# Latent attention with experts on one core: head weight products in groups of four, x normalised on GpSimd

## The chip, the cores and the metric

One core of a Trainium2 chip runs the whole program. The time is device microseconds of one execution, given as the median of the runs; beside it one execution was profiled.

## The reference, cut to what matters

```python
x = h                                        # (4, 512, 256)
xn = layernorm(x)
q_a  = rms_norm(xn @ w_q_a, g_q_a)           # rank 192
q    = (q_a @ w_q_b)                         # 16 heads of 128 plain + 64 rotary columns
kv_a = xn @ w_kv_a                           # 64 latent + 64 rotary columns
kv_nope = rms_norm(kv_a[..., :64], g_kv_a)
kv   = (kv_nope @ w_kv_b)                    # 16 heads of 128 key + 128 value columns
# rotary on q_pe and k_pe; causal softmax(q k^T / sqrt(192)) v; then @ w_o
# experts: softmax(xn @ router_w.T), top 8 of 64, at most 64 tokens an expert,
#   silu(gate) * up, down projection, summed with the normalised router weights
out = x + attention(xn) + experts(xn)
```

## The kernel before, in words

The program is written engine by engine with semaphores; the order on each engine is the order in the code. The 2048 tokens are 16 blocks of 128. `bank` is the PSUM memory, 8 banks of 512 float32 columns.

The stages are these. (1) Layer norm and the first product: VectorE takes `statistics(g)` and `normalise(g)` of four blocks at a time into `ROWS`; TensorE transposes them (`x_t`, L1007), ScalarE empties them (`xt_out`, L513), TensorE multiplies with the joined first weights of 384 columns (`first`, L1015) into banks 2 and 3 in turn, and ScalarE copies the result to `AL` (`first_out`, L517, L518) and sums its squares (L523). `root(g)` (L501) is ScalarE's square root of the variance. VectorE takes for each block the eight largest router logits (L732) and the sum of squares of the latent part (L733), and behind all blocks `match_replace` (L744), which finds the logits outside the top eight. GpSimd does the rotary products of the keys (L375, L378, L381) and scales the query latents (L385).

(2) The weights of the heads are multiplied together ahead of the attention, so that scores and outputs are taken on the 64 latent columns: for each head, `head_t` transposes four pieces of the weights into a bank (L1034 to L1037), ScalarE empties it (`WT`, L545), and `head_products` makes the combined query weights (L1045, L1046, gathered for eight heads in two banks) and the product of value and output weights (L1053, two heads in a bank, L549 the float16 high part on ScalarE, L758 the low part on VectorE). Between these, ScalarE and VectorE do what comes due: `V` (L772), the router's softmax (L777 to L792, L562), the scaled high and low parts of the combined weights (L566, L568, `combined_low`, L753) and the rotary columns of the query weights (L552, L554 and `low_scaled`).

(3) The keys are transposed (L1070) and split in high and low float16 parts (L574, L805), then the query latents (`qa_t`, L1083, L578, L811) and the selection keys of the router (L1092).

(4) The query stage projects and rotates the queries (`project`, L1106, `rotate`, L823). VectorE's first `rotate` waits for the router weights to be written to DRAM (`s_rowsd`), a transfer that SyncE issues behind GpSimd's L395. (5) The attention loop with the experts in it, and (6) the output product. Stages 4 to 6 are not edited.

## Time and profile before

| | |
|---|---|
| runs | 614.57, 614.6, 616.64 us, median 614.6 |
| profiled execution, span | 613.1 us |
| TensorE matmul busy | 577.1 us, 94% |
| VectorE busy | 428.4 us, 70% |
| GpSimd busy | 373.5 us, 61% |
| ScalarE busy | 354.3 us, 58% |

The span is from the first to the last instruction of the profiled execution. Its own time outside the profiler is not recorded; the median of the runs is 1.5 us above the span. Busy shares are averages over stages. The granted clock is that of TensorE, 1.00 for 2.4 GHz and 0.50 for 1.2 GHz.

### The profile page before, as it was taken

To read this page: it belongs to the slowest core of one execution; us is meant where nothing else is said; L and a number is where in the kernel's file an instruction comes from. 1 tells how busy PE (TensorE), PEld (TensorE's weight loads), DVE (VectorE), ACT (ScalarE), POOL (GpSimd) and SP (SyncE) were. 2 spreads that over 40 slices of the span, in tenths; PEclk is the share of its full clock that TensorE was granted. 3 is DMA by queue.
4 is the path that set the end of the run, shared out by engine and by line. 5 is a ranking of instruction groups with operands and counts; after the bars stand their busy time and mean duration, and the time that the engine had idled before them with its cause. 6 is when DMAs were issued, how large, how long until landed. Compare 5 with 4: busy or idle time off the path is not lost.

```text
span 613.1 us, 15737 instructions
## 1 busy us (share of the span) xinstructions
PE 577.1 (94%) x4698; PEld 395.2 (64%) x4698; DVE 428.4 (70%) x1172; ACT 354.3 (58%) x1118; POOL 373.5 (61%) x669
## 2 busy tenths in 40 slices
PE   3979998999899699999999999999999999998996
PEld 2645565555555577767777677777776777766885
DVE  6665366989899577777787786877878778776111
ACT  2852455766657567666666666666766666665000
POOL 0047014988879756766757667567676675765464
PEclk9995569999999899999999999999999999999999
DMA  8991040000000323333423333333333332320774
GB/s 294 233 384 67 1 111 1 2 1 1 0 0 4 66 44 70 98 78 70 98 69 96 76 73 85 74 96 66 71 94 77 92 71 69 98 40 11 195 220 144
DMA packets 62996, 52.68 MB, mean 86 GB/s; under 512 B 15600, under 2 KB 61552, under 8 KB 62704
## 3 DMA queue, kind: packets, MB, share of 16 engines
q1 hardware_dynamic: 55824, 42.36, 24.0%
q0 software_dynamic: 6144, 9.44, 9.3%
q10 hardware_dynamic: 992, 0.43, 0.3%
q8 instruction: 19, 0.31, 0.2%
q14 instruction: 17, 0.14, 0.1%
HBM read 38.86 MB, written 13.34 MB: 85 GB/s over the span
## 4 chain that ended last, share of the span: by engine, by line
PE 63%; DVE 3%; POOL 2%; DMA 1%; issue 1%; ACT 0%; SPq 0%; DVEq 0%; POOLq 0%
PE psum L1168 14%; PE psum L1157 13%; PE psum L1247 7%; PE psum L1138 7%; PE psum L1139 6%; PE psum L1140 6%; PE psum L1188 3%; PE psum L1141 2%; PE psum L1181 2%; PE psum L1198 2%; PE psum L1193 1%; DVE queries L830 1%; DMA first_by_slot<-first_tokens 1%; POOL work L421 1%; DVE work L823 0%
## 5 line engine op out<-in xcount | busy, mean ns | idle before, releaser
L421 POOL TENSOR_SCALAR work<-work,small 128x512 f32<-128x512 f32 (+3 forms) x224 | 132.8, 653 | 0.0
L614 ACT ACTIVATE work<-psum,small 128x512 f32<-128x512 f32 (+3 forms) x256 | 131.8, 524 | 0.5 <-DVE small L895 0.5
L401 POOL TENSOR_TENSOR small<-constants 1x1 f32<-1x1 f32 x192 | 55.1, 287 | 110.2 <-DVE small L901 108.0
L895 DVE TENSOR_REDUCE small<-psum 128x2 f32<-128x1024 f32 (+3 forms) x128 | 105.2, 822 | 11.7 <-PE psum L1141 9.6
L1157 PE MATMUL psum<-constants,work 128*128 128x128 f32 x640 | 102.0, 282 | 0.8 <-POOL work L421 0.5
L1168 PE MATMUL psum<-work,values 128*64 128x128 f32 x1280 | 98.1, 283 | 0.4 <-DVE queries L918 0.4
L622 ACT ACTIVATE work<-psum 128x512 f32<-128x512 f32 (+3 forms) x128 | 56.2, 439 | 67.2 <-PE psum L1157 67.2
L1157 PEld LDWEIGHTS psum<-constants,work 128*128 128x128 f32 x640 | 70.0, 142 | 19.3 <-POOL work L421 8.8
L1106 PE MATMUL psum<-work 128*128 128x512 f16 x320 | 79.4, 379 | 1.6 <-DVE work L811 1.6
L1168 PEld LDWEIGHTS psum<-work,values 128*64 128x64 f32 x1280 | 67.3, 136 | 20.6 <-issue 16.7
L1138 PE MATMUL psum<-keys_t,queries 128*128 128x512 f16 (+3 forms) x256 | 77.5, 303 | 1.4 <-DVE queries L830 1.4
L1139 PE MATMUL psum<-keys_t,queries 128*128 128x512 f16 (+3 forms) x256 | 76.9, 300 | 0.0
L1140 PE MATMUL psum<-keys_t,queries 128*128 128x512 f16 (+3 forms) x256 | 76.9, 300 | 0.0
L918 DVE TENSOR_TENSOR queries<-psum,queries 128x128 f32 (+1 forms) x128 | 37.0, 289 | 52.0 <-ACT queries L627 52.0
L439 POOL TENSOR_TENSOR work<-work,constants 128x256 f32<-128x256 f32 x64 | 46.7, 729 | 30.3 <-ACT work L588 30.2
L912 DVE COPY work<-psum 128x512 f32<-128x512 f32 (+3 forms) x128 | 60.9, 475 | 0.5 <-PE psum L1157 0.5
L627 ACT ACTIVATE queries<-psum 128x128 f32 (+1 forms) x128 | 35.3, 276 | 40.9 <-PE psum L1168 40.9
L588 ACT ACTIVATE work<-psum 128x512 f32<-128x512 f32 x64 | 38.1, 599 | 35.9 <-DVE work L823 34.4
L1141 PE MATMUL psum<-causal_mask,identity_bf 128*128 128x128 bf16 x256 | 56.3, 220 | 0.0
L429 POOL DMA_INDIRECT moe_sums<-work,indices x32 | 51.9, 1623 | 5.7 <-issue 5.7
L830 DVE TENSOR_TENSOR queries<-psum,queries 128x512 f16<-128x512 f32 (+1 forms) x64 | 43.7, 683 | 13.8 <-ACT queries L593 13.7
L614 ACT ACTIVATION_READ_ACCUMULATOR work<-psum,small 128x1 f32 x256 | 52.5, 205 | 0.0
(143 smaller groups left out, 1018.1 us busy)
## 6 DMA issues: line engine op xcount, KB each, us to landing
work<-in_L_ffn_w_gate_dram SPq DMA_DIRECT2D x32, 192.0 KB, 2.6
work<-in_L_ffn_w_up_dram SPq DMA_DIRECT2D x32, 192.0 KB, 2.7
work<-in_L_ffn_w_down_dram SPq DMA_DIRECT2D x32, 192.0 KB, 3.2
moe_sums<-queries SPq DMA_DIRECT2D x1, 4224.0 KB, 17.2
work<-moe_sums SPq DMA_DIRECT2D x32, 128.0 KB, 2.5
queries<-in_L_attn_h_dram SPq DMA_DIRECT2D x4, 512.0 KB, 8.0
queries<-in_L_attn_w_o_dram SPq DMA_DIRECT2D x1, 2048.0 KB, 26.2
token_rows<-work SPq DMA_DIRECT2D x1, 2048.0 KB, 22.0
```

The source lines that it names most:

```text
L421: pool.tensor_scalar(t, t, rinv[:, u % 4, s:s + 1], 1.0, ALU.mult, ALU.mult).then_inc(s_nrm[s], 1)
L614: ins = act.activation(PR[u % 4][:, s, 0:nk], bank[:, 2 * (u % 2) + s, 0:nk], ACT.Exp, bias=nmax[:, u % 4, s:s + 1], accum_out=sums[:, u % ...
L622: act.activation(PT[u % 2][:, 1, 0:nk], bank[:, 5, 0:nk], ACT.Copy).then_inc(s_pte[1], 1)
L895: dve.tensor_reduce(nmax[:, u % 4, :], bank[:, x:x + 2, 0:(i + 1) * P], AX.X, ALU.max, negate=True)\
L912: dve.tensor_copy(PT[u % 2][:, 0, 0:nk], bank[:, 4, 0:nk]).then_inc(s_pte[0], 1)
L1106: ins = pe.matmul(bank[:, n, :], x, w[c], start=(k == 0), stop=(k == 4))
L1138: pe.matmul(o[:, 0:nk], q[0], k[0], start=True, stop=False)
L1139: pe.matmul(o[:, 0:nk], q[0], k[1], start=False, stop=False)
L1140: pe.matmul(o[:, 0:nk], q[1], k[0], start=False, stop=False)
L1141: ins = pe.matmul(o[:, i * P:nk], identb[:, :], maskb[:, :], start=False, stop=True)
L1157: ins = pe.transpose(bank[:, 4 + s, k * P:(k + 1) * P], PR[u % 4][:, s, k * P:(k + 1) * P], ident)
L1168: ins = pe.matmul(bank[64 * s:64 * s + 64, 6, 0:P], V[:, b * QB + k, :], PT[u % 2][:, s, k * P:(k + 1) * P], start=(k == 0), stop=(k == i))
```

## The change

- The heads are taken in four groups of four. A group's transposes fill bank 4 (first 128 ranks), bank 5 (the other 64 ranks together with the key weights, which now lie in one tile `W1` of 128 partitions) and half of bank 1 (values). ScalarE empties banks 4 and 1, VectorE bank 5 (`middle_out`), 512 columns at a time. The value products of four heads share bank 0, and their high and low parts are taken 512 columns at a time.
- The normalisation of x (`ROWS`) and the high part of the rotary query weights move to GpSimd. `normalise(g)` on VectorE ends with the reciprocal root.
- `first_out` sums the squares from PSUM before it copies; the copy no longer goes ahead of it. `root(g + 2)` comes one block earlier.
- VectorE's `match_replace` is spread over the blocks 8 to 15, and the router's softmax over the groups. The sum over the selected logits, its reciprocal and so the router weights now come behind the last combined low part, ahead of the keys' low part.

The diff, cut (constants, semaphores and asserts are left out):

```diff
-        WQ1 = room(NH * RQ).rearrange("p (h n) -> p h n", h=NH)
-        WKV = room(NH * 256).rearrange("p (h n) -> p h n", h=NH)
+        W1 = room(NH * 256).rearrange("p (h n) -> p h n", h=NH)
         WO = room(NH * H).rearrange("p (h n) -> p h n", h=NH)
+        WT0, WT1, WTV = ([room(4 * n).rearrange("p (h n) -> p h n", h=4) for _ in range(2)] for n in (P, P, 64))
...
-            sp.dma_start(WQ1.rearrange("p h n -> p (h n)")[0:RQ - P, :], w_q_b[P:RQ, :]).then_inc(s_whead, 16)
-            sp.dma_start(WKV.rearrange("p h n -> p (h n)")[0:RK, :], w_kv_b).then_inc(s_whead, 16)
+            sp.dma_start(W1[0:RQ - P, :, 0:RQ], w_q_b[P:RQ, :].rearrange("p (h n) -> p h n", h=NH)).then_inc(s_whead, 16)
+            sp.dma_start(W1.rearrange("p h n -> p (h n)")[64:P, :], w_kv_b).then_inc(s_whead, 16)
...
+            for g in range(QB):
+                pool.wait_ge(s_rs, g + 1)
+                for j in range(4 * g, 4 * g + 4):
+                    ins = pool.tensor_scalar(ROWS[:, j, 0:H], x_sb[:, j, :], mv[:, j, 0:1], rs[:, j:j + 1],
+                                             ALU.subtract, ALU.mult)
+                ins.then_inc(s_xn, 1)
+            pool.wait_ge(s_cb, 4)
+            pool.wait_ge(s_whead, 48)
+            pool.tensor_scalar(heads(WC0[:, 0, :])[:, :, 64:P], WQ0[:, :, NOPE:RQ], gs[:, 0:1], 1.0, ALU.mult, ALU.mult)\
+                .then_inc(s_pehi, 1)
...
+            pool.tensor_scalar(heads(WC1)[0:64, :, 64:P], W1[0:64, :, NOPE:RQ], gs[0:64, 1:2], 1.0, ALU.mult, ALU.mult)\
+                .then_inc(s_pehi, 1)
...
-                act.activation(AL[:, j, 0:RQ], bank[:, 2 + j % 2, 0:RQ], ACT.Copy)
-                act.activation(AL[:, j, A_DUP:A_W], bank[:, 2 + j % 2, P:W_W], ACT.Copy).then_inc(s_al, 1)
-                act.wait_ge(s_al, j + 1)
                 if j >= 1:
                     act.wait_ge(s_ssq, j)
-                act.activation(sq_junk, AL[:, j, 0:RQ], ACT.Square, accum_out=ssq[:, 0, j:j + 1]).then_inc(s_ssq, 1)
+                o = bank[:, 2 + j % 2, :]
+                act.activation(sq_junk, o[:, 0:RQ], ACT.Square, accum_out=ssq[:, 0, j:j + 1]).then_inc(s_ssq, 1)
+                act.activation(AL[:, j, 0:RQ], o[:, 0:RQ], ACT.Copy)
+                act.activation(AL[:, j, A_DUP:A_W], o[:, P:W_W], ACT.Copy).then_inc(s_al, 1)
...
+            for n in range(5):
+                if n < 4:
+                    act.wait_ge(s_wt, n + 1)
+                    if n >= 2:
+                        act.wait_ge(s_vo, n - 1)
+                    act.activation(WT0[n % 2].rearrange("p h n -> p (h n)"), bank[:, 4, :], ACT.Copy)
+                    act.activation(WTV[n % 2].rearrange("p h n -> p (h n)"), bank[:, 1, 0:256], ACT.Copy).then_inc(s_wte, 1)
+                if n == 1:
                     act.wait_ge(s_v, 1)
                     act.activation(KR[:, :, 0:RK], V[:, :, :], ACT.Copy).then_inc(s_kr, 1)
-                if hd == 9:
+                if n >= 1:
+                    act.wait_ge(s_vo, n)
+                    act.activation(WVO[:, 0, 2 * n - 2:2 * n, :], bank[:, 0, :].rearrange("p (a n) -> p a n", a=2), ACT.Copy)\
+                        .then_inc(s_hivo, 1)
+                if n == 2:
                     act.wait_ge(s_sub, 1)
                     act.activation(EX, EX, ACT.Exp).then_inc(s_ex, 1)
-                if hd >= 8 and hd % 8 == 0:
-                    n = hd // 8 - 1
-                    act.wait_ge(s_cmb, n + 1)
-                    act.activation(heads(WC0[:, 0, :])[:, 8 * n:8 * n + 8, 0:64], heads(bank[:, 6 - 4 * n, :], 8), ACT.Copy,
+                if n >= 2 and n % 2 == 0:
+                    m = n // 2 - 1
+                    act.wait_ge(s_cmb, m + 1)
+                    act.activation(heads(WC0[:, 0, :])[:, 8 * m:8 * m + 8, 0:64], heads(bank[:, 6 - 4 * m, :], 8), ACT.Copy,
                                    scale=gs[:, 0:1]).then_inc(s_hic, 1)
-                    act.activation(heads(WC1)[0:64, 8 * n:8 * n + 8, 0:64], heads(bank[0:64, 7 - 4 * n, :], 8), ACT.Copy,
+                    act.activation(heads(WC1)[0:64, 8 * m:8 * m + 8, 0:64], heads(bank[0:64, 7 - 4 * m, :], 8), ACT.Copy,
                                    scale=gs[0:64, 1:2]).then_inc(s_hic, 1)
...
-                link(rsqrt(rs[:, a], sd[:, a], ve[:, a], nt[:, a]))
-                for j in range(4 * g, 4 * g + 4):
-                    ins = dve.tensor_scalar(ROWS[:, j, 0:H], x_sb[:, j, :], mv[:, j, 0:1], rs[:, j:j + 1],
-                                            ALU.subtract, ALU.mult)
-                ins.then_inc(s_xn, 1)
+                rsqrt(rs[:, a], sd[:, a], ve[:, a], nt[:, a]).then_inc(s_rs, 1)
...
+                if j == 8:
+                    dve.wait_ge(s_xn, QB)
+                for n in range(2 * j - 16, min(2 * j - 14, NB - 1)):
+                    if n >= 0:
+                        ins = others(n)
...
+            def middle_out(n):
+                dve.wait_ge(s_wt, n + 1)
+                if n >= 2:
+                    dve.wait_ge(s_vo, n - 1)
+                dve.tensor_copy(WT1[n % 2].rearrange("p h n -> p (h n)"), bank[:, 5, :]).then_inc(s_wt1, 1)
...
+            middle_out(0)
+            dve.wait_ge(s_rsd, 1)
+            rsqrt(rr, rsd, rv, rt).then_inc(s_rr, 1)
+            dve.wait_ge(s_rr, 1)
             for j in range(NB):
                 ins = dve.scalar_tensor_tensor(out=V[:, j, :], in0=AL[:, j, A_KV:A_PE], scalar=rr[:, 1, j:j + 1],
                                                in1=gkv, op0=ALU.mult, op1=ALU.mult)
             ins.then_inc(s_v, 1)
+            middle_out(1)
+            logits = AL[:, :, A_RT:A_W]
+            dve.tensor_tensor(EX, logits, M8[:, :, 0:1].broadcast_to([P, NB, E]), ALU.subtract).then_inc(s_sub, 1)
+            values_out_low(0)
+            dve.tensor_tensor(SEL, LR, logits, ALU.not_equal).then_inc(s_sel, 1)
+            middle_out(2)
+            dve.wait_ge(s_pehi, 2)
+            low_scaled(heads(WC0[:, 1, :])[:, :, 64:P], WQ0[:, :, NOPE:RQ], gs[:, 0:1],
+                       heads(WC0[:, 0, :])[:, :, 64:P]).then_inc(s_pelo, 1)
             values_out_low(1)
-            logits = AL[:, :, A_RT:A_W]
-            dve.tensor_tensor(SEL, LR, logits, ALU.not_equal).then_inc(s_sel, 1)
-            dve.tensor_tensor(EX, logits, M8[:, :, 0:1].broadcast_to([P, NB, E]), ALU.subtract).then_inc(s_sub, 1)
-            for n in range(2, 4):
-                values_out_low(n)
             combined_low(0)
-            values_out_low(4)
+            middle_out(3)
+            low_scaled(heads(WC1)[64:P, :, 64:P], W1[0:64, :, NOPE:RQ], gs[0:64, 1:2],
+                       heads(WC1)[0:64, :, 64:P]).then_inc(s_pelo, 1)
+            values_out_low(2)
             dve.wait_ge(s_ex, 1)
             dve.wait_ge(s_sel, 1)
             link(dve.tensor_reduce(den[:, 0, :], EX, AX.X, ALU.add))
-            values_out_low(5)
             link(dve.tensor_tensor(EX, EX, SEL, ALU.mult))
+            values_out_low(3)
+            combined_low(1)
             link(dve.tensor_reduce(den[:, 1, :], EX, AX.X, ALU.add))
             link(dve.scalar_tensor_tensor(out=den[:, 2, :], in0=den[:, 0, :], scalar=1e-20, in1=den[:, 1, :],
                                           op0=ALU.mult, op1=ALU.add))
             dve.reciprocal(den[:, 0, :], den[:, 2, :]).then_inc(s_den, 1)
...
+            def heads_t(n):
+                if n >= 1:
+                    pe.wait_ge(s_wte, n)
+                    pe.wait_ge(s_wt1, n)
+                for k in range(4):
+                    pe.transpose(bank[:, 4, k * P:(k + 1) * P], WQ0[:, 4 * n + k, 0:NOPE], ident)
+                for k in range(4):
+                    pe.transpose(bank[:, 5, k * P:(k + 1) * P], W1[:, 4 * n + k, 0:NOPE], ident)
+                for k in range(4):
+                    ins = pe.transpose(bank[:, 1, k * 64:(k + 1) * 64], W1[64:P, 4 * n + k, NOPE:256], ident[64:P, 64:P])
+                ins.then_inc(s_wt, 1)
+            def heads_products(n):
+                pe.wait_ge(s_wte, n + 1)
+                pe.wait_ge(s_wt1, n + 1)
+                w0, w1, wv = WT0[n % 2], WT1[n % 2], WTV[n % 2]
+                c = 6 - 4 * (n // 2)
+                for k in range(4):
+                    x = (4 * n + k) % 8
+                    pe.matmul(bank[:, c, x * 64:(x + 1) * 64], w0[:, k, :], w1[:, k, 64:P], start=True, stop=True)
+                for k in range(4):
+                    x = (4 * n + k) % 8
+                    ins = pe.matmul(bank[0:64, c + 1, x * 64:(x + 1) * 64], w1[:, k, 0:64], w1[:, k, 64:P], start=True,
+                                    stop=True)
+                if n % 2 == 1:
+                    ins.then_inc(s_cmb, 1)
+                if n == 0:
                     pe.wait_ge(s_wo, 16)
-                w, n, k = WT[hd % 2], hd // 2, hd % 8
-                c = 6 - 4 * (hd // 8)
-                pe.matmul(bank[:, c, k * 64:(k + 1) * 64], w[:, 0:P], w[:, RQ:256], start=True, stop=True)
-                ins = pe.matmul(bank[0:64, c + 1, k * 64:(k + 1) * 64], w[:, P:RQ], w[:, RQ:256], start=True, stop=True)
-                if k == 7:
-                    ins.then_inc(s_cmb, 1)
-                if n >= 2 and hd % 2 == 0:
-                    pe.wait_ge(s_lovo, n - 1)
-                r = 64 * (hd % 2)
-                pe.matmul(bank[r:r + 64, n % 2, 0:H], w[:, 256:320], WO[:, hd, :], start=True, stop=True)\
-                    .then_inc(s_vo, 1)
-            head_t(0)
-            for hd in range(NH):
-                if hd + 1 < NH:
-                    head_t(hd + 1)
-                head_products(hd)
+                else:
+                    pe.wait_ge(s_lovo, n)
+                for k in range(4):
+                    r = 64 * (k % 2)
+                    ins = pe.matmul(bank[r:r + 64, 0, k // 2 * H:(k // 2 + 1) * H], wv[:, k, :], WO[:, 4 * n + k, :],
+                                    start=True, stop=True)
+                ins.then_inc(s_vo, 1)
+            heads_t(0)
+            for n in range(4):
+                if n + 1 < 4:
+                    heads_t(n + 1)
+                heads_products(n)
```

## Rows read from the trace of the kernel before

**Rows 1.** Windows: stretch, its length, busy PE, PEld, DVE, ACT, POOL, clock, DMA, GB/s.
```profile
40.00:43.00 3.00, 0.03 (x1) 0.03 (x1) 2.96 (x12) 0.63 (x3) 3.00 (x3) 1.00 1.09 386
...
50.00:60.00 10.00, 10.00 (x39) 5.79 (x40) 5.80 (x13) 3.35 (x7) 8.66 (x12) 0.50 0.00 0
...
86.00:88.00 2.00, 1.66 (x8) 1.26 (x6) 1.94 (x4) 1.49 (x4) 0.00 (x0) 0.54 0.94 234
88.00:90.00 2.00, 1.95 (x16) 1.72 (x16) 2.00 (x4) 1.42 (x3) 0.00 (x0) 1.00 0.71 200
```

**Rows 2.** Timeline, first stage: start us, us, engine, line, operation, count, idle before.
```profile
8.09 1.38 DVE L714 TENSOR_SCALAR work<-queries 128x256 f32<-128x256 f32 x4
...
11.44 0.20 ACT L501 ACTIVATE queries<-queries 128x4 f32<-128x4 f32 x1 [3.05 <-DVE queries L698]
...
12.76 4.50 PE L1015 MATMUL psum<-queries 128*128 128x384 f32 x8 [1.26 <-ACT queries L513]
...
22.05 0.33 ACT L517 ACTIVATE queries<-psum 128x192 f32<-128x192 f32 x1 [0.20 <-PE psum L1015]
...
22.95 0.19 ACT L523 ACTIVATION_READ_ACCUMULATOR queries<-queries 128x1 f32 x1
```

**Rows 3.** Timeline from the last block's copy to the first head product.
```profile
38.22 0.38 ACT L518 ACTIVATE queries<-psum 128x256 f32<-128x256 f32 x1
...
38.67 2.34 POOL L375 TENSOR_TENSOR queries<-queries,constants 128x1024 f32<-128x1024 f32 x1 [37.55 <-ACT queries L518]
...
38.84 2.26 DVE L733 CUSTOM_DVE_ANT_0 queries<-queries 128x64 f32<-128x64 f32 x1
...
41.14 1.12 DVE L738 TENSOR_SCALAR queries<-queries 128x16 f32<-128x16 f32 x1
...
42.97 0.30 PEld L1045 LDWEIGHTS psum<-keys_t 128*128 128x128 f32 x2 [4.14 <-ACT keys_t L545]
```

**Rows 4.** Timeline, one head at the lower clock.
```profile
47.10 0.48 PE L1034 MATMUL psum<-constants,queries 128*128 128x128 f32 x1
...
48.02 0.69 PE L1045 MATMUL psum<-keys_t 128*128 128x64 f32 x2
...
48.63 0.48 PE L1046 MATMUL psum<-keys_t 128*64 128x64 f32 x2
...
48.90 1.06 PE L1053 MATMUL psum<-queries,keys_t 128*64 128x256 f32 x2
```

**Rows 5.** Timeline, from the end of the heads to the first rotation.
```profile
83.99 3.68 PE L1070 MATMUL psum<-constants,queries 128*128 128x128 f32 x16
...
85.65 1.53 DVE L753 SCALAR_TENSOR_TENSOR work<-psum,queries,work 128x512 f16<-128x512 f32 x2 [0.62 <-ACT work L568]
...
87.21 2.48 DVE L805 TENSOR_TENSOR keys_t<-psum,keys_t 128x512 f16<-128x512 f32 x4
...
98.05 1.08 DVE L823 TENSOR_TENSOR work<-psum,constants 128x256 f32<-128x256 f32 x3
```

**Rows 6.** Groups by line and shape, first 100 us: busy us, mean ns, idle before.
```profile
L772 DVE SCALAR_TENSOR_TENSOR values<-queries 128x64 f32<-128x64 f32 x16 | 4.4, 347 | 0.0
...
L805 DVE TENSOR_TENSOR keys_t<-psum,keys_t 128x512 f16<-128x512 f32 x4 | 2.5, 683 | 0.0
...
L574 ACT ACTIVATE keys_t<-psum 128x512 f16<-128x512 f32 x4 | 2.3, 594 | 0.5 <-PE psum L1070 0.5
...
L562 ACT ACT_TABLE_LOAD x1 | 1.3, 1283 | 0.0
...
L778 DVE TENSOR_TENSOR queries<-queries 128x1024 f32<-128x1024 f32 x1 | 1.2, 1211 | 0.0
...
L562 ACT ACTIVATE queries<-queries 128x1024 f32<-128x1024 f32 x1 | 1.1, 1057 | 0.0
```

**Rows 7.** GpSimd's scaling by line: duration ns min/median/max, first and last start.
```profile
L385 POOL TENSOR_SCALAR queries<-queries x16: 473/517/2493, 46.8 to 56.2; 128x256 f32<-128x256 f32 x16
```

**Rows 8.** DMA issues: size and median us from issue to landing.
```profile
token_rows<-work SPq DMA_DIRECT2D x1, 512.0 KB, 3.8
```

More of the change, by code:

```diff
@@ L141, in mla_moe_kernel @@
         assert at[0] <= B * HP * 2 * S
-        WT = [KT[:, n, :].bitcast(F32)[:, 0:320] for n in range(2)]
         LR, SEL, EX = (x_sb.rearrange("p j n -> p (j n)")[:, i * NB * E:(i + 1) * NB * E]
@@ L528, in _ @@
                 for n in range(4):
-                    if n == 2 and g + 2 < QB:
+                    if n == 1 and g + 2 < QB:
                         root(g + 2)
@@ L538, in _ @@
             act.wait_ge(s_cb, 4)
-            for hd in range(NH + 1):
-                if hd < NH:
-                    act.wait_ge(s_wt, hd + 1)
-                    if hd >= 2:
-                        act.wait_ge(s_vo, hd - 1)
-                    act.activation(WT[hd % 2], bank[:, 4 + hd % 2, 0:320], ACT.Copy).then_inc(s_wte, 1)
-                if hd >= 2 and hd % 2 == 0:
-                    act.wait_ge(s_vo, hd)
-                    n = hd // 2 - 1
-                    act.activation(WVO[:, 0, n, :], bank[:, n % 2, 0:H], ACT.Copy).then_inc(s_hivo, 1)
-                if hd == 14:
-                    act.wait_ge(s_whead, 48)
-                    act.activation(heads(WC0[:, 0, :])[:, :, 64:P], WQ0[:, :, NOPE:RQ], ACT.Copy,
-                                   scale=gs[:, 0:1]).then_inc(s_pehi, 1)
-                    act.activation(heads(WC1)[0:64, :, 64:P], WQ1[0:64, :, NOPE:RQ], ACT.Copy,
-                                   scale=gs[0:64, 1:2]).then_inc(s_pehi, 1)
-                if hd == 6:
+            for n in range(5):
[6 more added lines that the diff above has]
+                if n == 1:
@@ L739, in _ @@
             dve.tensor_scalar(rv[:, 1, :], ssq[:, 1, :], 1.0 / RK, RMS_EPS, ALU.mult, ALU.add).then_inc(s_rv, 1)
-            for j in range(NB):
-                ins = dve.match_replace(LR[:, j, :], M8[:, j, :], AL[:, j, A_RT:A_W], -3e38)
-            link(ins)
-            dve.wait_ge(s_rsd, 1)
-            rsqrt(rr, rsd, rv, rt).then_inc(s_rr, 1)
-            dve.wait_ge(s_rr, 1)
+            link(others(NB - 1))
             def low_scaled(dst, src, scale, high):
@@ L1202, in _ @@
             pe.wait_ge(s_cb, 2)
-            pe.wait_ge(s_lovo, HP)
+            pe.wait_ge(s_lovo, 4)
             pe.wait_ge(s_pelo, 2)
```

30 lines of the change are left out of this document (7 added, 23 removed).

## The prediction

> **What bounds the kernel now.** I read the page first. TensorE is busy 94% of the span and the chain that ended last is mostly its matmuls, but nothing in the attention and expert loops is edited. Those loops follow from the first DVE rotation of the query stage, at 98.05 us [rows 5]. So I take that instant as the marker: what the edited code does to it, the end does too. The windows over the first 100 us show the anomaly of that part [rows 1]: TensorE does 0.03 us of work between 40 and 43 us at a granted clock of 1.00, and afterwards the clock is 0.50, 1.2 instead of 2.4 GHz, right through the head products; it comes back between 86 and 88 us. What TensorE did before the fall is stand idle 4.1 us; before the rise it did 16 transposes back to back [rows 3, 5]. The timeline then gives three stretches.
>
> *To 38 us*, x is normalised, transposed and multiplied. Eight matmuls of 384 columns at first take 4.50 us, and then one block of tokens takes 1.29 us, TensorE being the bound: ScalarE starts 0.20 us behind it and is done 1.09 us later (22.05 to 23.14) [rows 2].
>
> *38 to 43 us* is a stall. When the last block is out (38.60), GpSimd starts its rotary product of 2.34 us 0.1 us before VectorE's sum of squares, and that, on 64 columns, lasts 2.26 us; the next small VectorE instruction lasts 1.12 us. ScalarE needs their result before it empties the first head's transposes, so TensorE's first product waits till 42.97 [rows 3].
>
> *43 to 84 us* are 16 heads, and TensorE is the bound at half clock: transposes of a head 0.92 us (47.10 to 48.02), the two products that combine the projections 0.88 (to 48.90), the value product 1.06 with its tail [rows 4]. That is 2.6 to 2.8 us a head, 41 us from 42.97 to 83.99. From 83.99 to 98.05 follows a chain of key transposes, low parts on VectorE and query inputs [rows 5].
>
> **The change, part by part.**
>
> *x on GpSimd.* Four instructions of 256 columns take 1.38 us on VectorE [rows 2]; a GpSimd tensor_scalar of the same width takes 0.47 at least, 0.52 at the median, and up to 2.49 when it collides with VectorE [rows 7], so 1.9 to 2.1 us a group. The first group's transposes come 0.5 to 0.7 us later. But ScalarE today starts to empty them only behind the root of group 1 at 11.44 [rows 2], which comes sooner when VectorE doesn't normalise. The first matmul stays at about 12.8: 0 (bounds -0.5 and +2). Later groups have 6 us each for these 2 us: 0.
>
> *Squares from PSUM, ahead of the copies.* The same ScalarE work, but the bank is now released after 0.20 + 1.09 = 1.29 us instead of 0.8 [rows 2], which is TensorE's own 1.29 us for the other bank. With some 0.1 us for the signal each group of four loses 0.15 to 0.25 us: +0.8 at the end of this stage, and the last block's signal is another 0.5 later: +1.3. Bounds 0.5 and 2.5.
>
> *Match replacement spread, weights of the rotary part on GpSimd.* The 16 replacements leave the time behind the stall, where they delayed the reciprocal root, and hide between blocks, where VectorE waits for ScalarE. The two GpSimd products over 1024 columns, at 0.47 to 2.34 us each [rows 3, 7], run while GpSimd has nothing (it is idle up to 38.67 [rows 3]), unless the head weights come so late that they reach 34 us; queued behind them is only the rotary product. 0. Nothing moves that product away from the sum of squares, so the stall stays, 1.3 us later: the ScalarE root at 43.7 instead of 42.4, evacuations of 512 and 256 columns 1.0 us (0.59 for 512 [rows 6]), and TensorE may go on at about 45.1. It has done 12 transposes instead of 8 and been idle since about 40: 5 us, longer than the idle time after which it fell. I expect the clock to fall again.
>
> *Heads in fours at half clock.* A group has 8 transposes of 128 columns at 0.22 us (16 took 3.68 [rows 5]) and 4 of half the width: 2.3 us instead of 3.7. The eight small products cost what they did, 4 x 0.88 = 3.5 us [rows 4]; the value products are 8 instructions of 256 columns, and 384 columns took 0.64 us at this clock (7 in 4.50 [rows 2]; the eighth was fast), so 8 x 0.43 = 3.4 us instead of 4. So 9.2 us a group instead of 10.8. Transposes of group 1 end at 47.4, products 50.9, value products 54.3, transposes of group 2 at 56.6.
>
> *What the order does to the clock.* The last two stand back to back: 5.7 us of dense work, where today every head has only about 1 us of value product and 0.9 of transposes between its short products. The 16 transposes at 84 us, 3.7 us dense, were enough to bring the clock back [rows 1, 5]. So I take the clock back at about 56 us. The Trainium skill, page TensorE: Matmul & The Clock Gate, Part 4: PE-mode transpose, says that transposes do not count as busy for the gate in the way matmuls do. The trace does not agree: what stood before its rise is 3.68 us of transposes and nothing else [rows 5]. By that rule only the value products would count, and the time would rather be that of rival C, 613 us.
>
> *With full clock from 56 us VectorE and ScalarE become the bound.* VectorE: first middle evacuation to 45.0, root some 1.3 (estimated: five small instructions, the small ones shown take 0.2 and a signal each [rows 2]), values 4.4 (16 instructions [rows 6]), second evacuation at 51.4, then subtraction 1.2, low part 0.7, comparison 1.2 [rows 6], third evacuation at 57.7. TensorE: group 1 products 56.6 to 60.1 (6.9 / 2), transposes of group 3 to 61.3, group 2 products to 64.7. ScalarE: high part at 60.9, table load and exp 1.3 + 1.1 [rows 6], two scaled copies 1.35, evacuation 3 at 65.6, high part 66.2. VectorE: combined low part 64.7 to 66.2 (1.53 [rows 5]), middle evacuation 3 to 66.9. Only then group 3: products to 68.7, values to 70.7. So the heads end at 70.7 instead of 83.9: -13.2.
>
> *The tail gets longer.* Behind the last group come the high part, two scaled copies (72.8), combined low part (74.4), and now before the keys' low part also a reduce over 1024 columns (1.2, as the subtraction) and two small ones, 1.7 us: keys' low part starts at 76.3, 5.6 us after the heads instead of 3.2 (83.99 to 87.21). From there 10.8 us to the marker as today [rows 5]: 87.1. The router weights (GpSimd 1.9 to 2.3 us, then a transfer of 3.8 [rows 3, 8]) are in by 82.5, hidden by these 10.8 us; uncovered they would cost what passes the marker. TensorE is idle from about 72.7 to 76.3 between the keys' transposes and the query inputs, 3.6 us, near the 4.1 after which it fell: at half clock the two projections and 24 transposes behind them would cost up to 4 us until the clock is back. I put 1.5 in (bounds 0 and 4).
>
> Sum: marker 98.05 to 88.6, -9.4 us. Span 613.1 to 603.7. The runs' median stands 1.5 us above the profiled span: **605 us**.
>
> **The rivals.**
>
> *A, the forecast: clock falls, comes back in one of the first two dense stretches.* A miss of the first costs 9.2 us of group at half instead of full clock, some 4 us. Own range 600 to 609.5. Chance 0.60.
>
> *B, it does not fall at all.* For: more work in front of the gap, and waits could turn out shorter, if GpSimd's product loses its race with VectorE. Against: the gap is worked out as 5 us. Group 1 could then run from 46.4 and group 2's transposes wait for VectorE's 51.4; heads end about 4 us earlier than in A: 600 to 601. Chance 0.05.
>
> *C, half clock through all four groups.* For: 40 us of a fully busy TensorE but full of short matmuls did not raise it [rows 1], and the value products use 64 columns of weights. Against: density. TensorE is then bound: 45.1 + 3 x 2.3 + 4 x 6.9 = 79.6 instead of 83.9, but the tail is 2.4 longer: about -1.7 to the marker, 613 us; 611 to 615.5. The change then gives what its shorter transposes give and its tail takes it back. Chance 0.25.
>
> *D, slower: half clock into the query stage.* As C, but the clock is not back by the keys' transposes, because they and the projections are now parted by VectorE's longer tail. Then, by 0.43 us for 512 columns at one pass and 0.22 for a transpose, 15 matmuls of projections take 3.2 us more than at full clock and 24 transposes 2.6, less what VectorE hides: 613 + 5 = 618. It decides if the clock in the 10 us before the first rotation is 0.50. Today it is 1.00 from 88 us [rows 1]. Chance 0.10.
>
> **How the numbers follow.** The likeliest is A, 605. Holding A and B and most of C, the range is 600 to 615, leaving out D, the last of C and the earliest of B. About 0.5% (3 us) is what a measurement can tell from no change. Faster: A, B and a quarter of C, 0.71; within: the rest of C, 0.19; slower: D, 0.10.
>
> **What would show it.** TensorE's first product of the heads waits till about 45 us. Granted clock 0.50 from there and 1.00 from 54 to 60 us (A), never 0.50 (B), 0.50 to 80 (C). Heads over near 71. VectorE's sum of squares of the last block again above 2 us. First matmul of 384 columns at about 12.8 and the last block's copy at about 39.9. Keys' low part 5 to 6 us behind the last value product. First rotation at 86 to 91. From there the loops take what they took. I would be wrong if the value products spread out beyond 0.43 us apart, if GpSimd's normalisation falls behind the 6 us of a group, or if the clock of the products depends on something other than how closely they stand.

## The result, and the profile after

The changed kernel takes 605.19 us (median of four runs, 604.70 to 606.59) against 614.65 (614.57 to 616.64) for the one before on the same chip: ratio 0.985, 95% interval 0.9834 to 0.9865. The forecast was 605.

The head of the page of the profiled execution after, and its busy rows:

```profile
span 603.2 us, 15689 instructions
...
PE 558.1 (93%) x4682; PEld 388.3 (64%) x4682; DVE 427.9 (71%) x1156; ACT 346.2 (57%) x1104; POOL 395.4 (66%) x687
```

Windows of the kernel after, columns as in [rows 1], first the stretch from the stall to the first rotation, then pieces of it:

```profile
38.00:90.00 52.00, 38.83 (x233) 27.79 (x232) 40.35 (x95) 23.52 (x52) 22.32 (x24) 0.84 0.35 109
44.00:46.00 2.00, 0.00 (x0) 0.00 (x0) 1.97 (x5) 0.00 (x0) 2.00 (x2) 1.00 1.08 386
50.00:52.00 2.00, 2.00 (x10) 1.78 (x8) 1.86 (x7) 0.87 (x2) 1.19 (x3) 0.50 0.01 2
54.00:56.00 2.00, 0.83 (x4) 0.00 (x0) 2.00 (x8) 0.32 (x1) 2.00 (x4) 0.68 0.00 0
56.00:58.00 2.00, 1.61 (x14) 1.41 (x15) 2.00 (x3) 1.34 (x3) 2.00 (x4) 1.00 0.00 0
70.00:72.00 2.00, 2.00 (x11) 1.24 (x9) 1.62 (x2) 1.09 (x3) 0.00 (x0) 0.50 0.00 0
78.00:80.00 2.00, 2.00 (x11) 1.88 (x9) 1.67 (x3) 0.96 (x2) 0.00 (x0) 0.50 0.54 118
84.00:86.00 2.00, 1.90 (x17) 1.57 (x15) 1.25 (x3) 1.88 (x4) 0.00 (x0) 1.00 0.93 225
```

The same stretch of the kernel before, a row that was not shown:

```profile
38.00:90.00 52.00, 47.54 (x192) 27.79 (x191) 30.29 (x84) 21.60 (x44) 20.87 (x23) 0.57 0.35 112
```

Read the eighth figure first, the granted clock: 0.84 where it was 0.57. TensorE does nothing from 44 to 46 us, goes on at 0.50, and has the full 2.4 GHz again from 56 us, not from 88 us as in [rows 1]. It goes through 1.2 GHz twice more, at about 70 and 78 us. Its busy time falls from 47.54 to 38.83 us, and VectorE's rises from 30.29 to 40.35: VectorE is now the busier of the two.

The timeline after, columns as in [rows 2], for the first stage, the stall, the first groups and the tail:

```profile
15.78 5.46 PE L1026 MATMUL psum<-queries 128*128 128x384 f32 x8 [0.78 <-ACT queries L525]
...
42.79 0.39 ACT L535 ACTIVATE queries<-psum 128x256 f32<-128x256 f32 x1
43.26 2.34 POOL L387 TENSOR_TENSOR queries<-queries,constants 128x1024 f32<-128x1024 f32 x1 [7.83 <-ACT queries L535]
43.42 2.25 DVE L739 CUSTOM_DVE_ANT_0 queries<-queries 128x64 f32<-128x64 f32 x1
...
45.92 0.92 DVE L750 TENSOR_SCALAR queries<-queries 128x16 f32<-128x16 f32 x1
...
47.99 0.72 PE L1047 MATMUL psum<-constants,queries 128*128 128x128 f32 x4 [4.51 <-ACT queries L558]
48.12 2.36 POOL L393 TENSOR_TENSOR queries<-queries 128x1024 f32<-128x1024 f32 x1
48.12 2.40 DVE L711 TENSOR_TENSOR queries<-queries 128x32 f32<-128x32 f32 x1
50.11 1.97 PE L1061 MATMUL psum<-queries 128*128 128x64 f32 x8
...
52.91 1.91 PE L1075 MATMUL psum<-queries 128*64 128x256 f32 x7
...
55.56 0.68 DVE L763 COPY queries<-psum 128x512 f32<-128x512 f32 x1
56.39 0.63 PE L1047 MATMUL psum<-constants,queries 128*128 128x128 f32 x4 [1.56 <-DVE queries L763]
...
66.11 0.69 DVE L763 COPY queries<-psum 128x512 f32<-128x512 f32 x1
66.95 1.08 PE L1061 MATMUL psum<-queries 128*128 128x64 f32 x8 [2.68 <-DVE queries L763]
68.89 1.97 PE L1075 MATMUL psum<-queries 128*64 128x256 f32 x8 [0.26 <-DVE w_values_out L767]
...
75.87 2.42 DVE L816 TENSOR_TENSOR keys_t<-psum,keys_t 128x512 f16<-128x512 f32 x4
...
88.35 1.07 DVE L834 TENSOR_TENSOR work<-psum,constants 128x256 f32<-128x256 f32 x3
```

The marker, the first rotation, is at 88.35 instead of 98.05 us [rows 5], 9.7 us earlier; the span is 9.9 us shorter (603.2 for 613.1). So the loops behind the marker gave nothing. In front of it the first wide matmul starts 3.0 us later (15.78 for 12.76, [rows 2]) and the last block's copy 4.6 us later (42.79 for 38.22, [rows 3]). VectorE's sum of squares again lasts 2.25 us beside GpSimd's rotary product, TensorE waits 4.51 us, and then the heads, which took 41 us, take 22.9 (47.99 to 70.86).

### The profile page after: what moved, and what is told of

Read it like the earlier page. It is cut to its first block, busy times and chain, and to the rows that moved or that the text cites. A ratio compares the mean times of both kernels' runs of the same rounds, so it can differ in the third digit from the quotient of the medians.

```text
span 603.2 us, 15689 instructions
## 1 busy us (share of the span) xinstructions
PE 558.1 (93%) x4682; PEld 388.3 (64%) x4682; DVE 427.9 (71%) x1156; ACT 346.2 (57%) x1104; POOL 395.4 (66%) x687
## 4 chain that ended last, share of the span: by engine, by line
PE 62%; issue 3%; DVE 3%; POOL 2%; DMA 1%; ACT 0%; SPq 0%; DVEq 0%; POOLq 0%
PE psum L1192 14%; PE psum L1181 13%; PE psum L1162 7%; PE psum L1164 6%; PE psum L1163 6%; PE psum L1271 5%; PE psum L1212 3%; PE psum L1165 2%; PE psum L1205 2%; PE psum L1222 2%; PE psum L1217 1%; DVE queries L841 1%; DMA first_by_slot<-first_tokens 1%; POOL work L433 1%; POOL moe_sums L441 1%
## 5 line engine op out<-in xcount | busy, mean ns | idle before, releaser
L413 POOL TENSOR_TENSOR small<-constants 1x1 f32<-1x1 f32 x192 | 53.6, 279 | 111.3 <-DVE small L912 109.0
L451 POOL TENSOR_TENSOR work<-work,constants 128x256 f32<-128x256 f32 x64 | 46.7, 730 | 22.9 <-ACT work L595 22.8
L441 POOL DMA_INDIRECT moe_sums<-work,indices x32 | 51.4, 1607 | 5.7 <-issue 5.7
## 6 DMA issues: line engine op xcount, KB each, us to landing
queries<-in_L_attn_w_o_dram SPq DMA_DIRECT2D x1, 2048.0 KB, 21.8
```

The source lines that it names most:

```text
L441: pool.indirect_dma_start(moe_d, bass.IndirectOffsetOnAxis(idx[:, 2 * q + 1:2 * q + 2], 0), Y[q % 2], None, bounds_check=2 * MROWS - 1, co ...
```

## Experiments

The marker is compared in each, since nothing behind it is edited. The time behind it is 514.8 us in the kernel after, 515.0 before, and between 512.5 and 517.7 in all others, which is as much as one of the smaller parts is worth.

**One part alone: x normalised on VectorE again** (the rest as after).

```diff
-  pool.wait_ge(s_rs, g + 1)
-  for j in range(4 * g, 4 * g + 4):
-      ins = pool.tensor_scalar(ROWS[:, j, 0:H], x_sb[:, j, :], mv[:, j, 0:1], rs[:, j:j + 1], ALU.subtract, ALU.mult)
-  ins.then_inc(s_xn, 1)
   # VectorE, behind the root of group g:
+  for j in range(4 * g, 4 * g + 4):
+      ins = dve.tensor_scalar(ROWS[:, j, 0:H], x_sb[:, j, :], mv[:, j, 0:1], rs[:, j:j + 1], ALU.subtract, ALU.mult)
+  ins.then_inc(s_xn, 1)
```

> The changed kernel with x normalised on VectorE again, all else as changed. My account: GpSimd's 1.2 us a block instead of VectorE's 0.35 is what puts the first matmul of 384 columns at 15.78 instead of 12.76; with it undone that matmul is at about 12.8, the first head transposes at 38.7 to 39 instead of 42.0, and all that follows moves by 3 us: 602 us. Rival (GpSimd off the path later on, its cost hidden by the first loads): no change, 605. Second rival: VectorE's work back among the statistics delays groups 1 to 3 so that only 1 of the 3 us comes back: 604.

Measured: 600.56 us (600.27 to 602.48), ratio to the kernel before 0.9777 (0.9752 to 0.9803); marker 83.8 us. The wide matmuls start at 12.69 us, as they did before. So the normalisation on GpSimd, which the prediction priced at nothing, costs what its own account said, 3 us up to the heads and through them: the last middle evacuation stands at 63.20 instead of 66.11. The marker moves by 4.5, more than was expected. The other 1.6 us arise behind the heads, where this profiled execution has the clock at 0.50 for 3.4 us (73.2 to 76.6) and that of after for 6.8 (75.8 to 82.6); how much of it belongs to the normalisation is not shown.

**What makes it dear: one operand a constant.** GpSimd multiplies by 1 instead of by the reciprocal root, so the scaling by it is left out.

```diff
-  pool.tensor_scalar(ROWS[:, j, 0:H], x_sb[:, j, :], mv[:, j, 0:1], rs[:, j:j + 1], ALU.subtract, ALU.mult)
+  pool.tensor_scalar(ROWS[:, j, 0:H], x_sb[:, j, :], mv[:, j, 0:1], 1.0, ALU.subtract, ALU.mult)
```

> The changed kernel with GpSimd's normalisation as (x - mean) times the constant 1, so one operand from memory a partition instead of two; the scaling by the reciprocal deviation is left out. GpSimd's scaling elsewhere (one such operand, multiply and multiply, same 256 columns) took 0.47 us, the normalisation 1.22. If the second operand from memory is what costs: 0.47 to 0.55 us, the first matmul of 384 columns at about 12.8 and 602 us. If the subtraction is what costs, or mixed operations: 1.2 us again, 605.

The line's durations (minimum, median, maximum in ns), after:

```profile
L371 POOL TENSOR_SCALAR work<-queries x16: 1205/1225/1302, 8.1 to 32.0; 128x256 f32<-128x256 f32 x16
```

and with the constant:

```profile
L371 POOL TENSOR_SCALAR work<-queries x16: 1132/1140/1224, 8.3 to 30.7; 128x256 f32<-128x256 f32 x16
```

The second per-row operand is worth 0.08 us of 1.22. What is left to tell this instruction from the 0.47 to 0.52 us of [rows 7] is its subtraction before the multiplication, where those multiply twice. That those write over their own input does not explain it: in after, a GpSimd tensor_scalar that multiplies twice into another tile takes less for four times the columns:

```profile
33.22 1.12 POOL L377 TENSOR_SCALAR work<-queries 128x1024 f16<-128x1024 f32 x1
```

The subtraction was not run by itself, so this is by exclusion. The one execution took 601.29 us, not the 605 expected for this outcome: its marker is at 85.45, and the clock is at 0.50 there only from 46.4 to 53.3 and from 66.9 to 70.3 us. Little of that difference can be the instruction's, as the first wide matmul starts at 15.62 where in after it is 15.78.

**The stall: the rotary products of the keys moved.** In after they stand ahead of the scaling that follows the reciprocal root; here behind it.

```diff
-  pool: kpe * cos, kpe * sin (two halves), their sum      # 7 us
   pool: wait root; AL[:, j, 0:A_KV] *= rr                  # 16 instructions
+  pool: kpe * cos, kpe * sin (two halves), their sum
```

> The changed kernel with GpSimd's rotary products of the keys behind its scaling of the query latents. My account: the collision with VectorE's sum of squares is the stall in front of the heads (TensorE idle 43.5 to 48.0). Without it TensorE goes on at about 45.3, idle 1.8 us, the granted clock stays 1.00 there, the values on VectorE end at about 51 instead of 55.7, the heads at 66 instead of 70.9: 600 us. Rival (the chain of small VectorE steps and not the collision is the wait): TensorE still goes on at 47 or later, 604 to 605. Rival (the collision only moves to the heads, where VectorE's large products meet GpSimd's): start at 45.3 but heads at 69 or later, 603 to 605.

> The same move of the rotary products in the kernel before, heads one by one. If the half clock of 41 us is what its heads cost and the idle 4.1 us is what brings it: TensorE idle only about 1.5 us, clock 1.00 through the heads, their 41 us become 22 to 28, and the kernel is 13 to 18 us faster, 597 to 602, as fast as the changed one or faster. If the number of hand-overs and evacuations bounds the heads, whatever the clock: 2 to 4 us faster, 611 to 613. If the clock falls all the same within the heads, for their short matmuls: also 611 to 613, with 0.50 in the windows behind 50 us.

The second is the same move in the kernel before. In after: 601.50 us (603.05, 602.54, 600.47, 596.88), ratio 0.976 (0.9715 to 0.9805), marker 85.6. In before: 612.12, 610.99, 612.45 and 602.13, at a mean clock of 0.959 to 0.963 in the first three and 0.980 in the last. These are two outcomes of one kernel, and no single ratio describes both. TensorE's wait, moved in after:

```profile
45.42 1.12 PE L1047 MATMUL psum<-constants,queries 128*128 128x128 f32 x4 [1.71 <-ACT queries L558]
```

and moved in before:

```profile
40.76 0.43 PE L1045 MATMUL psum<-keys_t 128*128 128x64 f32 x2 [1.10 <-ACT keys_t L545]
```

The stall is gone (4.51 to 1.71, 4.14 to 1.10), and the second middle evacuation comes at 50.78 instead of 55.56. But the clock fell all the same. Windows of after with the move:

```profile
44.00:46.00 2.00, 0.58 (x3) 0.58 (x4) 1.83 (x9) 0.99 (x3) 0.00 (x0) 0.86 1.09 387
46.00:48.00 2.00, 2.00 (x12) 1.55 (x10) 1.93 (x8) 0.00 (x0) 1.42 (x3) 0.50 1.04 368
```

and of before with it:

```profile
40.00:42.00 2.00, 1.24 (x6) 0.60 (x6) 2.00 (x23) 0.88 (x3) 0.00 (x0) 0.86 1.04 361
42.00:44.00 2.00, 2.00 (x10) 1.37 (x10) 1.90 (x16) 0.44 (x1) 0.00 (x0) 0.50 1.04 345
```

The first expectation's own account, a clock of 1.00, failed; of the second's three outcomes the last came, the clock at 0.50 in the heads, in three executions of four. An idle of 4 us is thus not what the clock needs in order to fall: here it fell behind waits of 1.1 and 1.7 us. Nor is such a wait always followed by a fall. The kernel of three parts below waits 1.40 us at the same place, to 41.51, and its clock is 1.00 up to 48.2. Executions of one kernel differ as well: the 602.13 us stands 9 to 10 us below its three others, at the higher mean clock.

**The clock by itself.** In the kernel before, 34 transposes of the identity, which nothing reads, fill the stall; nothing else is changed.

```diff
   if hd + 1 < NH:
       head_t(hd + 1)
+  if hd == 0:
+      for _ in range(34):
+          pe.transpose(bank[:, 7, 0:P], ident, ident)
   head_products(hd)
```

> The kernel before, with 34 transposes of the identity (nobody reads them) on TensorE in the 4 us in which it waits for the first head's evacuation. If the clock falls because TensorE does next to nothing there, it now stays 1.00 through all heads, and the kernel takes what the quickest run of the one with the rotary products moved took, 602, or 600 to 604: the 10 us that the clock alone is worth, with the heads still one by one. If the short matmuls of the heads make it fall anyway, it falls a few us later and the kernel takes 611 to 615. If hand-overs bound the heads at full clock: clock 1.00, but 610 or more.

The timeline and the 38 to 90 us window with the filler:

```profile
39.46 3.93 PE L1062 MATMUL psum<-constants 128*128 128x128 f32 x34
43.59 0.43 PE L1045 MATMUL psum<-keys_t 128*128 128x64 f32 x2 [0.19 <-ACT keys_t L545]
...
69.76 0.38 PE L1053 MATMUL psum<-queries,keys_t 128*64 128x256 f32 x1
...
84.95 1.08 DVE L823 TENSOR_TENSOR work<-psum,constants 128x256 f32<-128x256 f32 x3
```

```profile
38.00:90.00 52.00, 45.16 (x287) 28.92 (x286) 36.72 (x101) 28.49 (x59) 24.76 (x29) 0.97 0.35 112
```

Measured: 599.52 us (599.25 to 605.26), ratio 0.9777 (0.9726 to 0.9829). The first head product starts 0.6 us *later* than in before (43.59 for 42.97, [rows 3]), and the marker still comes at 84.95 instead of 98.05. Its heads take 26.5 us (43.59 to 70.14) where before they took 41. So the fall of the clock costs the kernel before 15 us, more than the whole change gives. The clock is not up throughout: it is at 0.50 from 75.4 to 78.8 us, behind the heads, and the slowest of the four executions, 605.26, has a mean clock of 0.981 where the others have 0.996 and 0.997. What stood in the gap here was transposes alone. The Trainium skill, page TensorE: Matmul & The Clock Gate, Part 4: PE-mode transpose, has it that transposes do not count as busy for the gate in the way matmuls do; this trace does not agree, with 34 of them ahead of a clock that stays up through all the heads.

**Why a group is short at half clock.** First the order of the four value products of a group (two instructions each, eight in a row of the timeline), so that those of the same half of the output partitions stand together. Then all of them to the lower half: the odd heads' products are written over those of the even heads, whose results are lost, and the upper half is not written.

```diff
-  for k in range(4):
-      r = 64 * (k % 2)
+  for k in (0, 2, 1, 3):      # first kernel
+      r = 64 * (k % 2)
```

```diff
-      r = 64 * (k % 2)
+      r = 0                   # second kernel
```

> The changed kernel with the value products in the order 0, 2, 1, 3, so that only one of three neighbours goes to the other half of the columns. My account: eight of these instructions took 2.1 us at half and 1.15 us at full clock, not 3.4 and 1.7, because neighbours with outputs in different halves of the partitions run at the same time. In this order they take about 2.9 and 1.5 us, the group at half clock 0.7 to 0.9 us longer, and the whole 0 to 2 us longer, as VectorE bounds most of the heads: 605 to 607. Rival (the weights of neighbours are only loaded sooner, no overlap of the products): the same 2.1 and 1.15 us, 605.

> The changed kernel with all value products written to the lower half of the partitions; the odd heads' value weights are left out by it. The order of the products did not matter in the run before; if it is the two halves that run beside each other, whatever the order, then with one half eight instructions take 3.4 us at half clock and 1.7 at full, 0.43 and 0.21 apart, instead of 2.0 and 1.1. The rival, that products of a dense series simply follow each other faster than the lone ones of before, gives 2.0 and 1.1 again. Total 603 to 608, as VectorE bounds most of it.

The value products of the first two groups in the first kernel (half clock, then full):

```profile
52.77 1.97 PE L1075 MATMUL psum<-queries 128*64 128x256 f32 x8
...
59.13 1.08 PE L1075 MATMUL psum<-queries 128*64 128x256 f32 x8
```

and in the second, where the clock came back during the first eight:

```profile
52.65 2.48 PE L1075 MATMUL psum<-queries 128*64 128x256 f32 x8
...
58.66 1.89 PE L1075 MATMUL psum<-queries 128*64 128x256 f32 x8
```

Order does nothing, against the first expectation's own account: 603.73 us (603.54 to 605.66), ratio 0.982 (0.9802 to 0.9838). But at full clock eight instructions take 1.89 us when all go to one half of the partitions and 1.08 when they are shared out. Their starts lie 0.43 us apart at half clock with one half, and in pairs 0.43 apart with two. The distance with one half, 0.22 us at full clock, is the same whether two neighbours write the same columns or others, so it is not the writing over that parts them. Products for the two halves of the output partitions run beside each other. The second kernel's one execution took 605.67 us.

**Squares back behind the copies.**

```diff
-  act: square from PSUM (+ sum), copy 192, copy 256 -> release the bank
+  act: copy 192, copy 256 -> release the bank; square from the copied tile (+ sum)
```

> The changed kernel with the squares again taken from the copied tile, behind the copies. By my account taking them first holds the bank 0.5 us longer and stretches a block by 0.05 us, so undoing it gives back 0.6 to 0.8 us over 16 blocks and another 0.5 at the last signal: 603.9. If it is hidden behind the stall and the clock: 605.2 +- 0.5.

604.70 us (602.54 to 605.69), ratio 0.9849 (0.9831 to 0.9867): not to be told from after. The last copy of 256 columns starts 0.45 us earlier in its profile (42.34 for 42.79), so some half a microsecond is all that this part costs in its stage. The marker of that execution is at 86.56, 1.8 us earlier than in after, but its clock is at 0.50 for 3.4 us at 75 to 79 instead of 6.8, and it is the quickest of its four (602.54).

**The three parts together, then with fillers.** The first kernel is after with x on VectorE, squares behind the copies and the rotary products late. The second is after itself with unread transposes of the identity in the four places where TensorE waits (38, 34, 22 and 26). The third is the first with such fillers (10, 17, 19 and 30).

```diff
   heads_t(0)
+  fill(10, 7)
   for n in range(4):
+      if n == 1: fill(17, 2)
       if n + 1 < 4: heads_t(n + 1)
+      if n == 3: fill(19, 2)
       heads_products(n)
   ...
+  fill(30, 1)                 # ahead of the wait for the scaled QAN
```

> The changed kernel with three parts together: x normalised on VectorE, squares behind the copies from the copied tile as before, the rotary products behind the scaling of the query latents. By my account the first two give 4.6 and about 1 us, the third 3.7: 596, or 594 to 598. If the clock takes part of it back, because in each form it is at half for three or four short stretches somewhere: 599 to 601, no better than the best of the single ones.

> The changed kernel with unread transposes of the identity in its four idle stretches of TensorE: 38 in front of the second group's transposes, 34 in front of the third's, 22 in front of the last group's products, 26 in front of the query inputs. In the kernel before, filling one stretch gave 15 us. Here VectorE bounds the heads from 56 us on whatever the clock, so a full clock shortens only the last group's value products (1 us) and the stretch from 76 to 83 us (two projections and transposes at half clock, 3 us): 600 to 602. If the clock is what the changed kernel still loses most by, as in the kernel before: 595 or less. If the fillers run over and delay: 605 or more.

> The three parts together (x on VectorE, squares as before, rotary products late) with fillers of 10, 17, 19 and 30 unread transposes in its four idle stretches. It was 598.3 with the clock at half for 14 us in three places. VectorE bounds the heads, so 1 to 3 us come back: 595 to 597.5. If the clock is off the path there: 598.

Windows, after with fillers, then the third kernel:

```profile
38.00:90.00 52.00, 46.78 (x365) 36.80 (x364) 40.36 (x94) 24.92 (x54) 25.27 (x28) 1.00 0.36 117
```

```profile
38.00:90.00 52.00, 47.05 (x359) 35.26 (x358) 41.63 (x89) 28.41 (x54) 35.02 (x39) 1.00 0.35 112
```

| kernel | us (range) | ratio to before (95%) | marker |
|---|---|---|---|
| after | 605.19 (604.70-606.59) | 0.985 (0.9834-0.9865) | 88.35 |
| three parts | 598.34 (598.13-599.08) | 0.9726 (0.9707-0.9745) | 81.9 |
| after, fillers | 603.76 (602.13-604.79) | 0.9819 (0.9801-0.9838) | 85.3 |
| three parts, fillers | 591.66 (590.74-592.75) | 0.9636 (0.9617-0.9656) | 76.6 |

None of the three came out as expected: 0.3 us above the range for the three parts, 1.8 above the 600 to 602 for after with fillers, 3.3 below the 595 for the third. In after a clock of 1.00 from 38 to 90 us moves the marker by only 3 us: the middle evacuations stay at 46.80, 55.06, 58.84 and 65.61 us, against 55.56 and 66.11 for the second and fourth without fillers, so VectorE decides. And the time moves less than the marker, since the clock is at 0.50 once more where the query stage hands over to the attention, for 10.2 us (194.4 to 204.6) against 3.4 in after (202.1 to 205.5). After with fillers:

```profile
195.00:200.00 5.00, 2.94 (x13) 1.54 (x12) 2.75 (x6) 3.17 (x9) 2.21 (x5) 0.50 0.20 44
```

With the three parts changed the evacuations stand at 39.98, 46.20, 49.99 and 56.74, and the fillers are worth 6.7 us, or 5.5 by the two ratios, as the two ran on different chips. The third kernel beats both, by 22 us (3.6%) against before and 13.5 against after.

What the grouping itself is worth at full clock can be read from the heads alone, from the instant at which TensorE goes on: one by one 26.5 us (the filler in before), in groups 21.8 (after with fillers, 47.65 to 69.47). At that instant the transposes of two heads are done in the one, those of four in the other. At the clocks that the two kernels really had it is 41 and 22.9. So of the 18 us that the heads lost by the change, 14.5 are the half clock of the kernel before, 4.7 the groups, and 1.1 are given back to the half clock of the kernel after. The totals 591.66 and 599.52 do not isolate this: the third kernel also has its rotary products late.

**The softmax denominator behind the keys' low part**, in the kernel above (15 fillers instead of 30 in the last place).

```diff
-  dve: reduce EX, den, reciprocal
   dve: keys' low part (4 instructions)
+  dve: reduce EX, den, reciprocal
```

> As the one before, and the sum over the selected logits with its reciprocal behind the keys' low parts instead of in front of them (15 fillers in the last stretch). Those take 1.7 us in front of the keys' low part on VectorE; behind it they delay the router weights, whose transfer then ends at about the first rotation less 2 us: 1.7 us less than the one before, 593.5 to 596. If the router weights come too late for the first rotation, or the 1.7 us only move behind the keys' low part, where VectorE is the bound as well: no change.

593.35 us (591.59 to 595.65), ratio 0.9671 (0.9646 to 0.9697), marker 77.1. No gain: VectorE's timeline shows the keys' low part earlier, and the reduce, now behind it, delays the next query tile's low part: it starts at 68.76, and in the third kernel at 68.20, where the keys' low part starts at 65.86.

```profile
64.73 2.48 DVE L808 TENSOR_TENSOR keys_t<-psum,keys_t 128x512 f16<-128x512 f32 x4
67.14 1.21 DVE L809 TENSOR_REDUCE queries<-queries 128x16 f32<-128x1024 f32 x1
...
68.76 1.22 DVE L818 TENSOR_TENSOR work<-psum,work 128x512 f16<-128x512 f32 x2
```

## Why the prediction was right, and where its steps were not

**The clock, the main step: right in its time, not in its stretch.** The changed kernel won 9.5 us mainly because TensorE has 2.4 GHz from 56 us on. That the clock is the lever is shown by the filler in before, which changes no work of the heads and gives 15 us; the 18 us that the heads lost pay for a start 5.0 us later and a tail 3.4 us longer. Forecast: falls again behind the stall, back at about 56 us, behind the dense end of the first group. It is 0.50 at 50 to 52, 0.68 over 54 to 56, 1.00 from 56 to 58. Rival A held; B (it never falls) and C (half clock through four groups) did not. But the pair that the prediction named, the first group's value products with the next transposes behind them, never stood together: the products end at 54.83, TensorE then idles 1.56 us for the second middle evacuation, and a mean of 0.68 over 54 to 56 puts the rise at about 55.3, inside that idle. So the first group alone brought the clock back, 6.8 us of TensorE work without a gap, and that it came at the forecast time is partly luck. Why this did it and 40 us of heads in the kernel before did not stays open: no run isolates how closely the products stand from the other differences.

**Its reason for the fall: too simple.** The prediction took the 4.1 us idle [rows 3] as what brings the clock down. With waits of 1.10 and 1.71 us it fell as well in the profiled executions, with one of 1.40 us it did not, and executions of one kernel differ. What decides between them stays open.

**"The first matmul stays at about 12.8: 0": wrong, +3.0 us.** GpSimd's normalisation was priced by a tensor_scalar of the same width that multiplies twice (0.47 to 0.52 us, [rows 7]); it takes 1.22. The bound for this step reached +2 and the value was outside it. Undoing the part gives back 2.9 us through the heads and 4.5 at the marker.

**"+1.3" for squares from PSUM: too much.** The blocks from the first wide matmul to the last copy's end take 27.4 us (15.78 to 43.18) instead of 25.8 (12.76 to 38.60), 1.6 more; but of this the first eight matmuls account for 0.96 (5.46 for 4.50 us), and these took 5.11 and 5.17 us in the two variants of before, which leave this stage alone. Undoing the part shows 0.45 us in the copies, from a start 0.1 us later, and no difference in the time that can be told.

**"TensorE may go on at about 45.1": 47.99.** The last block's copy ends at 43.18 us where 39.9 was forecast, 3.0 of it from the start of the stage; the stall behind it is as forecast, a sum of squares of 2.25 us and an idle of 4.5 (forecast 5). The next VectorE instructions fit too, 0.92 us on 16 columns. The Trainium skill, page SBUF — State Buffer, section Who interferes with whom, says that a VectorE instruction with two SBUF inputs contends with a GpSimd one that reads SBUF, and that the later one waits as a whole. The two-input instructions here agree: 2.25 and 2.40 us beside GpSimd's 2.34 and 2.36, where a one-input replacement in between takes 0.20. That sentence does not cover the one-input tensor_scalar of 16 columns, which takes 0.92 us there and 0.16 in its next instance; why is not shown.

**"9.2 us a group" at half clock: 6.8, and this made the time good.** Transposes took 2.2 us (forecast 2.3; the first four were still at full clock), the small products 2.6 (3.5), the value products 2.1 (3.4). The last was priced from 384-column matmuls that follow each other; here products of even and odd heads go to different halves of the output partitions and run side by side, as the two value-product kernels show. (The "7 in 4.50; the eighth was fast" behind its price is a misreading: in the trace the starts lie 0.64 us apart up to the sixth, and the clock rose before the seventh. The 0.64 itself is right.) The small products were priced from 0.88 us of one head, where two of each kind alternate; grouped, eight of the first kind take 50.11 to 52.00, and the eight of the second, all to the lower half, 0.11 us apart, the 0.8 us behind it. The first group thus ended at 54.8 us, where 54.3 was forecast with a start 2.9 us earlier: two errors of the same size and opposite sign.

**"Second middle evacuation at 51.4": 55.56.** Not foreseen was a second collision of the same kind: VectorE's multiplication inside the reciprocal root, 32 columns, lasts 2.40 us beside GpSimd's last rotary instruction, and the values, scaled behind it, and this evacuation follow. With the rotary products late it is at 50.78 us. These 4.2 us were made up by 61 us, since TensorE's next transposes and products already ran at full clock: ScalarE's table load starts at 61.02 (forecast 60.9) and the last middle evacuation at 66.11 (66.2).

**VectorE and ScalarE bound from 56 us: right.** Heads end at 70.86 (forecast 70.7), keys' low part starts at 75.87 (76.3), the rotation at 88.35 (88.6). The longer tail was foreseen: 5.0 us between heads and keys' low part (5.6 forecast, 3.2 before), and 12.5 instead of 10.8 us from there to the marker, of which the prediction put 1.5 to the clock; it is 0.50 at 78 to 80 and 1.00 at 84 to 86. Rival D, half clock into the query stage, came this far and no further: from 75.8 to 82.6 us, with 1.00 in the last 5 us before the rotation. The router's weights and the replacements cost nothing that shows.

So the place of each limit, the time of the clock's return and the tail were read right. That the total is exact is luck in good part: a stage that ended 3.3 us late and an evacuation 4.2 us late met products that were priced too high and a clock that came back before the pair that was to bring it.

## What to carry to other kernels

Read the granted clock before any busy time: here a stretch at 1.2 GHz hid 15 us, and the cheapest cure was neither less work nor another order but unread transposes in TensorE's waits. Price a GpSimd instruction from a row with the same operations, not only the same shape. And before a small VectorE instruction is left on the path that sets the end, look which long GpSimd instruction it will meet.

## What the runs showed of the hardware

- The clock fell to 1.2 GHz behind waits of 1.1 and 1.7 us as well as of 4 us, and not behind one of 1.40; four executions of one kernel took 602.13 us at a mean clock of 0.980 and 610.99 to 612.45 at 0.959 to 0.963. With 34 unread transposes, 3.93 us, in the wait it stayed at 2.4 GHz through the heads.
- Four float32 products (eight instructions) of 256 columns with 64-column weights take 1.08 us at 2.4 GHz shared out over both halves of the output partitions, in either of two orders, and 1.89 us into one half.
- A GpSimd tensor_scalar over 256 columns takes 0.47 to 0.52 us when it multiplies twice and 1.14 to 1.22 when it subtracts first, and 1.12 us over 1024 columns when it multiplies twice; VectorE does the latter four times in 1.38 us [rows 2].
